# Softplus in one ScalarE pass, one state's decays made ahead, and samples written out, in a four-layer kernel with two selective scans

## The edit

Softplus becomes one activation per half from PSUM to SBUF, followed by a preload of the table set that holds exp and log. In layer 2 the decays of state 7 of every chunk go to an SBUF buffer, one unit earlier than the others. The loop over the samples is written out in every engine's program.

```diff
-                s.LE, s.TA, s.MK = (take(w) for _ in range(3))
+                s.EARLY = take(w)
...
+            def early(s, u):
+                return u % SN == 7
...
# every engine's program
-            with e.Fori(0, B) as b:
+            for b in range(B):
...
# GpSimd, layer 3
-                def sum_dt(c):
-                    e.wait_ge(S.dt_steps, 2 * c + 2)
-                    e.wait_ge(S.softplus, 6 * c + 6)
-                    nc.gpsimd.tensor_tensor(S.DT[c % 2], S.DT[c % 2], S.LE, ADD).then_inc(S.dt_made, 1)
...
# TensorE, layer 2
-            def sum_dt2(g, h):
-                mm(bank(7 - h), EYE, S2.DT[g % 2][:, ch(h)], True, False)
-                mm(bank(7 - h), EYE, S2.MK[:, ch(h)], False, False)
-                mm(bank(7 - h), EYE, S2.LE[:, ch(h)], False, True).then_inc(S2.dt_summed, 1)
...
# ScalarE, layer 2 (the six parts of softplus2 and copy_dt2 are gone)
+            def exp_and_log():
+                e.preload_act_table_set("natural_log_exp_and_others")
+
+            def softplus2(g):
+                e.wait_ge(S2.dt_raw, 2 * g + 2)
+                if g >= 2:
+                    e.wait_ge(S2.decay, 2 * SN * (g - 1))
+                    e.wait_ge(S2.du_ready, g - 1)
+                for h in range(2):
+                    col = 2 * (g // NCH) + h
+                    act(S2.DT[g % 2][:, ch(h)], bank(7 - h), ACT.Softplus,
+                        bias=DTB2[:, col:col + 1]).then_inc(S2.dt_made, 1)
+                exp_and_log()
...
-                    if u >= 2:
+                    if u >= 2 and not S.early(u):
...
+                    if S.early(u) and u >= SN:
+                        e.wait_ge(S.scanned, u - SN + 1)
                     for h in range(2):
                         col = (2 * k + h) * SN + n
-                        act(bank(S.banks(u)[h]), S.DT[u // SN % 2][:, ch(h)], ACT.Exp,
+                        o = S.EARLY[:, ch(h)] if S.early(u) else bank(S.banks(u)[h])
+                        act(o, S.DT[u // SN % 2][:, ch(h)], ACT.Exp,
                             scale=AN2[:, col:col + 1]).then_inc(S.decay, 1)
...
-                    if u + 1 < S.units:
+                    if u + 1 < S.units and not S.early(u + 1):
                         decays(u + 1)
+                    if u + 2 < S.units and S.early(u + 2):
+                        decays(u + 2)
...
-                        if n in (0, 3, 5, 6, 8):
-                            softplus2(g + 1, 1 + (0, 3, 5, 6, 8).index(n))
-                        if n in (10, 11):
-                            copy_dt2(g + 1, n - 10)
+                        if n == 6:
+                            softplus2(g + 1)
...
# ScalarE, layer 3 (three parts before, at n = 2, 3, 4; now at n = 3)
+                def softplus(c):
+                    e.wait_ge(S.dt_raw, c + 1)
+                    if c >= 2:
+                        e.wait_ge(S.decay, SN3 * (c - 1))
+                        e.wait_ge(S.du_ready, c - 1)
+                    act(S.DT[c % 2], raw, ACT.Softplus, bias=DTB3[:, 0:1]).then_inc(S.dt_made, 1)
+                    exp_and_log()
...
# VectorE
-            def log_small2(g):
-                e.wait_ge(S2.softplus, 10 * g + 8)
-                V.scalar_tensor_tensor(S2.both(S2.MK), S2.raw(), 13.0 / 16, S2.both(S2.MK), ADD, MUL).then_inc(S2.dt_steps, 1)
...
-                a, b, first = S.long(u), S.Q[u % 7], 2 * n
+                a, b, first = S.EARLY if S.early(u) else S.long(u), S.Q[u % 7], 2 * n
...
-                def log_small(c):
-                    e.wait_ge(S.softplus, 6 * c + 6)
-                    V.scalar_tensor_tensor(bank(6), bank(6), 13.0 / 16, S.E, ADD, MUL).then_inc(S.dt_steps, 1)
-                    e.wait_ge(S.dt_steps, 2 * c + 1)
-                    V.memset(SM[:, 12:13], 0.0)
-                    V.copy_predicated(S.LE, S.MK.bitcast(mybir.dt.uint32), bank(6)).then_inc(S.dt_steps, 1)
```

More of the change, by code:

```diff
@@ L188, in __init__ @@
                 s.DT, s.DU = ([take(NT) for _ in range(2)] for _ in range(2))
-                s.LE, s.E, s.MK, s.R = (take(NT) for _ in range(4))
+                s.R = take(NT)
                 s.BW = [take(2 * NT) for _ in range(4)]
@@ L199, in __init__ @@
                 s.dt_raw = sample_sem("s3_dt_raw")
-                s.softplus = sample_sem("s3_softplus")
-                s.dt_steps = sample_sem("s3_dt_steps")
                 s.dt_made = sample_sem("s3_dt_made")
@@ L286, in __init__ @@
                 s.dt_raw = sample_sem("s2_dt_raw")
-                s.softplus = sample_sem("s2_softplus")
-                s.dt_steps = sample_sem("s2_dt_steps")
-                s.dt_summed = sample_sem("s2_dt_summed")
                 s.dt_made = sample_sem("s2_dt_made")
@@ L343, in prepares @@
                 return sum(2 if v % NCH else 1 for v in range(g + 1))
-            def raw(s):
-                return PS[:, 6:8, :][:, ::-1, :]
+            def early(s, u):
+                return u % SN == 7
             def both(s, ap):
@@ L401, in program @@
         lim_set = sem("lim_set"); act_setup = sem("act_setup"); pe_setup = sem("pe_setup"); vec_ready = sem("vec_ready")
-        sample_done = sem("sample_done"); next_sample = sem("next_sample")
+        sample_done = sem("sample_done"); sample_begun = sem("sample_begun"); next_sample = sem("next_sample")
         first_loaded = sem("first_loaded"); x_loaded = [sem(f"x_loaded{i}") for i in range(4)]; spec_loaded = sample_sem("spec_loaded")
@@ L493, in _ @@
                            h_reluV, spec_loaded]
-            past_layer2 = [S2.rows_ready, S2.rows_copied, S2.rows_stored, S2.dt_raw, S2.softplus, S2.dt_steps, S2.dt_made,
-                           S2.dt_summed, S2.prepared, S2.seamed,
+            past_layer2 = [S2.rows_ready, S2.rows_copied, S2.rows_stored, S2.dt_raw, S2.dt_made, S2.prepared, S2.seamed,
                            S2.du_ready, S2.decay, S2.drive, S2.scanned, S2.carried, S2.weighed_dve, S2.weighed_pool,
@@ L537, in sample @@
             def sample(ap, b):
-                return ap[bass.ds(b, 1), :, :].rearrange("o p l -> (o p) l")
+                return ap[b]
             for i in range(4):
@@ L571, in meet @@
             e.wait_ge(next_sample, b + 1)
+            e.sem_inc(sample_begun, 1)
         @block.gpsimd
@@ L672, in block3 @@
                         if n == 6 and S.has(c + 1):
-                            sum_dt(c + 1)
                             make_du(c + 1)
@@ L906, in steps2 @@
                 mm(bank(7 - h), DTW2[32:32 + RANK, at:at + P], S2.R[32:32 + RANK, :]).then_inc(S2.dt_raw, 1)
-            def sum_dt2(g, h):
-                e.wait_ge(S2.softplus, 10 * (g + 1))
-                e.wait_ge(S2.dt_steps, g + 1)
-                mm(bank(7 - h), EYE, S2.DT[g % 2][:, ch(h)], True, False)
-                mm(bank(7 - h), EYE, S2.MK[:, ch(h)], False, False)
-                mm(bank(7 - h), EYE, S2.LE[:, ch(h)], False, True).then_inc(S2.dt_summed, 1)
             def scan2():
@@ L929, in scan2 @@
                     g, n = u // SN, u % SN
[L930 to L934, removed]
+                    if g + 1 == KDIR * NCH:
                         project_z(n)
@@ L981, in block2 @@
                             steps2(0, h)
-                    if j == 4:
-                        for h in range(2):
-                            sum_dt2(0, h)
                     if j == 5:
@@ L1057, in project_x @@
                 def project_x(j):
-                    e.wait_ge(S.dt_steps, 2 * min(j + 2, NCH))
+                    e.wait_ge(S.dt_made, min(j + 2, NCH))
                     mm(bank(6), W23[:, :], xn_mid(j)).then_inc(x2_proj, 1)
@@ L1065, in rows @@
                     if j >= 1:
-                        e.wait_ge(S.dt_steps, 2 * j)
+                        e.wait_ge(S.dt_made, j)
                     if j >= 2:
@@ L1291, in split2 @@
                 act(S2.R[0:40, :], bank(7)[0:40, :], ACT.Copy).then_inc(S2.rows_copied, 1)
[L1293 to L1325, removed]
@@ L1327, in copy_dt2 @@
-            def copy_dt2(g, h):
-                e.wait_ge(S2.dt_summed, 2 * g + h + 1)
-                act(S2.DT[g % 2][:, ch(h)], bank(7 - h), ACT.Copy).then_inc(S2.dt_made, 1)
+            def exp_and_log():
[10 more added lines that the diff above has]
+                exp_and_log()
@@ L1407, in scan2 @@
                 decays(0)
-                softplus2(1, 0)
                 for u in range(S.units):
                     g, n = u // SN, u % SN
-                    if u + 1 < S.units:
+                    if u + 1 < S.units and not S.early(u + 1):
                         decays(u + 1)
+                    if u + 2 < S.units and S.early(u + 2):
+                        decays(u + 2)
                     if n == 2 and g:
@@ L1426, in scan2 @@
                             split2(g + 2)
-                        if n == 15:
-                            softplus2(g + 2, 0)
                     if u + 2 < S.units and S.of(u + 2)[1]:
@@ L1435, in scan2 @@
                 take_y(KDIR * NCH - 1)
```

(14 more changed lines are left out.)

## The program it belongs to

```
delta = softplus(dt @ dt_proj_w.T + dt_proj_b)
h     = exp(delta * A) * h + (delta * u) * B     # for each channel and state, along the sequence
y     = sum over states of h * C
```

## Baseline

| | |
|---|---|
| median of 3 runs | 36,871.66 us (36,847.74 to 36,881.73) |
| profiled execution: its span | 36,882.7 us |
| instructions | 298,078 |
| VectorE busy | 31,959.7 us, 87% |
| TensorE busy | 31,182.5 us, 85% |
| GpSimd busy | 28,596.0 us, 78% |
| ScalarE busy | 24,679.3 us, 67% |
| DMA of instructions (two queues) | 9.67 and 10.94 MB |
| load of a quarter of x, 512 KB | 4.2 us from issue to landing, median |

### One profiled run, no edit

How to read it: one execution, slowest core, us unless ns; L and a number is a source line. 1 busy time by engine, 2 the same in 40 slices (tenths; PEclk the granted TensorE clock), 3 DMA queues, 4 the chain that set the end, 5 groups by cost and what they waited for, 6 DMA issues and landing times. The chain is left out here.

```text
span 36882.7 us, 298078 instructions
## 1 busy us (share of the span) xinstructions
PE 31182.5 (85%) x69732; PEld 12933.9 (35%) x69732; DVE 31959.7 (87%) x22739; ACT 24679.3 (67%) x46805; POOL 28596.0 (78%) x13244
## 2 busy tenths in 40 slices
PE   8888888888888888888888888888888888888888
PEld 3333333333333333333333333333333333333333
DVE  8969889698896988969889798896988969889698
ACT  6757667576675766757667576675766757667576
POOL 6949869498694986949869497694976949769497
PEclk9999999999999999999999999999999999999999
DMA  3424434244342443424434244342433424434244
GB/s 118 164 96 163 143 115 164 95 164 143 117 164 96 164 143 116 163 95 164 143 116 164 97 164 142 117 164 95 164 140 119 164 95 164 141 119 163 96 164 140
DMA packets 1387462, 5030.81 MB, mean 136 GB/s; under 512 B 164272, under 2 KB 165816, under 8 KB 1381440
## 3 DMA queue, kind: packets, MB, share of 16 engines
q1 hardware_dynamic: 1385536, 5010.20, 39.1%
HBM read 4938.25 MB, written 71.30 MB: 136 GB/s over the span
## 5 line engine op out<-in xcount | busy, mean ns | idle before, releaser
L712 PE MATMUL PS<-WORK,CST 128*128 128x512 f32 x37568 | 18564.5, 641 | 3435.7 <-POOL WORK L612 1542.5
L601 POOL TENSOR_TENSOR WORK<-WORK,XN 128x1024 f32<-128x1024 f32 x7024 | 16408.1, 2363 | 252.3 <-ACT BIG L1157 252.3
L712 PEld LDWEIGHTS PS<-WORK,CST 128*128 128x128 f32 x37568 | 7456.4, 204 | 14479.7 <-issue 11148.6
L1157 ACT ACTIVATE PS<-WORK,AN 128x512 f32<-128x512 f32 x17408 | 11314.4, 680 | 936.3 <-DVE WORK L1779 200.4
L1772 DVE TENSOR_TENSOR_SCAN PS<-PS,HST,WORK 128x1024 f32<-128x1024 f32 x4224 | 9905.0, 2345 | 171.8 <-ACT PS L1157 160.8
L1772 DVE TENSOR_TENSOR_SCAN WORK<-PS,HST,WORK 128x1024 f32<-128x1024 f32 x1920 | 4497.6, 2343 | 30.8 <-ACT PS L1157 30.8
L1157 ACT ACTIVATE WORK<-HST,WORK,AT 128x1 f32<-128x1 f32 x6144 | 2329.4, 379 | 1864.6 <-POOL WORK L601 1824.6
L1779 DVE TENSOR_TENSOR WORK<-PS,WORK 128x1024 f32<-128x1024 f32 x2624 | 3214.0, 1225 | 90.5
L682 POOL MEMSET XN<- 128x66 f32 x32 | 4.9, 153 | 4018.5 <-DVE SM L1650 3833.9
L612 POOL TENSOR_TENSOR WORK<-WORK,CWIDE 128x1024 f32<-128x1024 f32 x1296 | 3063.0, 2363 | 13.3 <-DVE WORK L1772 13.3
L712 PE MATMUL PS<-QLAST,CST 128*128 128x512 f32 x4672 | 2523.5, 667 | 580.7 <-POOL QLAST L612 307.7
(11 more groups left out here) (186 smaller groups left out, 34655.9 us busy)
## 6 DMA issues: line engine op xcount, KB each, us to landing
XN<-xbc_rows SPq DMA_DIRECT2D x4096, 512.0 KB, 3.7
WORK<-xbc_rows SPq DMA_DIRECT2D x2816, 512.0 KB, 4.4
CWIDE<-xbc_rows SPq DMA_DIRECT2D x2304, 512.0 KB, 3.8
BIG<-in_spec_dram SPq DMA_DIRECT2D x32, 2048.0 KB, 12.0
X<-in_x_dram SPq DMA_DIRECT2D x68, 512.0 KB, 4.2
xbc_rows<-L0S SPq DMA_DIRECT2D x512, 64.0 KB, 3.4
out_dram<-X SPq DMA_DIRECT2D x64, 512.0 KB, 4.0
xbc_rows<-WORK SPq DMA_DIRECT2D x128, 32.0 KB, 1.6
```

What stands on the lines that cost most here:

```text
L601: nc.gpsimd.tensor_tensor(S.both(S.Q[u % 7]), S.both(S.DU[u // SN % 2]), S.wide(S.BW, u).unsqueeze(1).to_broadcast([P, 2, NT]), MUL).then_ ...
L712: return nc.tensor.matmul(o, w, r, start=start, stop=stop)
L1157: return nc.scalar.activation(o, i, f, **k)
```

## A guess before measuring

GpSimd, with almost no idle time, was taken to bound layer 2's scan, most of every sample. Gains of 5 + 4 + 1 + 3 = 13 us per sample, times 16, about 210 us, gave 36,660 us, range 36,400 to 36,860.

## Timing with the edit

The kernel now needs 2.0% more time.

The changed kernel takes 37,587.24 us (median of 4 runs, 37,573.13 to 37,598.71) against 36,861.82 us of the kernel before (4 runs, 36,847.74 to 36,881.73): 1.0198 times as long, 95% interval 1.0184 to 1.0213. It is slower by 725 us, 45 us per sample. The profiled execution's span is 37,580.6 us.

A forecast was written before the change was run, and what follows sets the result against it.

The forecast's parts named there:

- The bound of layer 2's scan: Layer 2's scan: GpSimd, about 52 us per chunk, sets its length; reliefs of other engines give 5 us per sample.
- what the decays made early cost: Layer 2's scan: decays made early bridge one state, 3.6 us of VectorE work, while ScalarE is closed; no cost was counted.
- The way to the other side: Layer 2's scan: closed ScalarE delays decays 1 us per chunk, GpSimd waits; 640 us lost, 37,300 us; chance of slower 0.11.
- The terms outside layer 2's scan: Gains per sample: 4 us at layer 3's ramp, 1 ahead of layer 2's scan, 3 between samples.
- Ahead of layer 3's scan: Layer 3: the shorter chain to the first step helps the ramp, 4 us per sample.
- ahead of layer 2's: Ahead of layer 2's scan: the same shorter chain to the first step gains 1 us per sample.
- at a sample's end: Between samples: VectorE idles 9.5 us; written-out samples can save up to 4.5 us of it, 3 taken.

## Afterwards

### Why the prediction was wrong

**The main cause of the measured 725 us.** In layer 2 the change has one scan per chunk read its decays from SBUF instead of PSUM. Such a scan, with both inputs in SBUF, and GpSimd's multiplications from SBUF cannot run at the same time, and GpSimd is the engine that sets the pace of this scan. With the decays back in PSUM and all else as changed the kernel took 36,497 us against 37,587: this part costs 1,090 us, and everything else in the change wins 355 (the kernel before took 36,852 us in the same set of runs). Scans measured by themselves, ahead of the first sample, took 2.2 us each from PSUM and from SBUF with GpSimd idle. With GpSimd multiplying, those from PSUM stayed at 2.2 us and those from SBUF took 4.36 us, and GpSimd's instructions grew from 2.34 to 4.32 us beside them.

The Trainium skill states this rule in "SBUF — State Buffer", section "Who interferes with whom": "A DVE instruction with two SBUF inputs contends with a GpSimd instruction that reads SBUF". The measured pair, 4.36 and 4.32 us with both inputs in SBUF and 2.2 and 2.34 us with one in PSUM, agrees.

**The bound of layer 2's scan: right.** The prediction said that GpSimd with about 52 us of work per chunk sets the pace, so that the softplus passes taken from the other engines are mostly hidden. With the decays all in PSUM and the rest as changed this scan fell from 1,648.4 to 1,644.2 us per sample, 4.2 us, where 5 had been taken.

**The step that failed: what the decays made early cost.** The prediction took them as a help only ("the decays made early bridge one state"), and priced the scan that reads them (state 7's, one in 16) like every other. Measured, it took 6.1 us instead of 2.34, and with GpSimd's wait behind it cost 67.5 us per sample: 1,080 us that the sum did not have. The diff showed it: the scan's first input changes from a PSUM pair to a buffer in WORK, where its second input lies already, and GpSimd was busy for 99 of 100 us. Once GpSimd was found to have no slack, the next question should have been what in the change can make it stand still.

**The way to the other side: right in form, wrong in cause.** It had ScalarE, closed by table loads and softplus passes, hold up the decays and GpSimd wait with them, for 37,300 us. ScalarE is closed for 3.9 us per chunk as said (two table loads of 1.28 us, two passes), but with no decays made ahead VectorE waited for them only 32.6 us in 1,200, GpSimd stayed busy for 99.5 of 100 us, and the kernel was faster than before (36,497 us). What was meant to bridge the closed stretch was itself the loss. The way's price was also counted over 40 chunks per sample, of which only 32 are in layer 2, where GpSimd sets the pace.

**The terms outside layer 2's scan: all in the right direction, too small.** Ahead of layer 3's scan the change won 4.9 us per sample for 4 taken, ahead of layer 2's 5.6 for 1, at a sample's end 4.4 for 3, and behind layer 2's scan and in layer 1 the traces show another 4.8 that weren't in the sum (up to 2.3 of them may be variation between executions: by so much those two stages were shorter in another trace of the kernel before, in which only scans ahead of the first sample were added). Samples written out, with nothing else changed, gave 87 us. That is why the change without its early decays came to 36,497 us and not to the forecast 36,660; it lies inside the range, which the whole change doesn't.

### What to carry to other kernels

Where GpSimd works beside VectorE, look at each VectorE instruction for how many of its tensor inputs lie in SBUF: moving one operand from PSUM to SBUF can make two busy engines exclude each other though neither got any more work. Price it as about one instruction's length taken from the engine without slack (here, for a scan of 2.3 us, 2.1 us per chunk for the first such scan and 1.7 for a second one added to it), not as the time that the blocked instruction shows. And before a wait is bridged, see whether it reaches the engine that sets the pace.

### What the runs showed of the hardware that had not been expected

- A VectorE scan of 128 x 1024 with both inputs in SBUF took 2.2 us beside an idle GpSimd, 4.36 us when the two took turns, and in the kernel 6.0 us on average over all 512 (up to 7.6), where in 456 of them GpSimd ended one instruction and ran one more ahead of the waiting scan. The profile counts the blocked time as busy, on either engine: VectorE showed 99% in 100 us in which it ran 51 instructions instead of 56.
- A switch of ScalarE's tables showed 1.28 us and nothing more. The timeline of the changed kernel:

```profile
5738.20 0.17 ACT L1130 ACTIVATE HST<-PS 128x2 f32<-128x2 f32 x1 [0.58 <-DVE WORK L1702]
5738.39 1.28 ACT L1130 ACT_TABLE_LOAD   x1
5739.69 1.27 ACT L1130 ACTIVATE WORK<-PS,DTB 128x512 f32<-128x512 f32 x2
5740.97 1.28 ACT L1268 ACT_TABLE_LOAD   x1
5742.27 0.39 ACT L1130 ACTIVATE QLAST<-HST,QLAST,AT 128x1 f32<-128x1 f32 x1
```

The Trainium skill, "ScalarE: Activation LUTs", section "What ACT_TABLE_LOAD costs", gives 1,283 ns for the load and a drain of 1,380 ns with it, 2.66 us for a switch. The load agrees; the drain does not show here: both neighbours begin or end within 0.02 us of it, so a switch cost about 1.3 us, and the measurement decides.
- With only the samples written out, and no loop left in any engine's program, the two instruction queues moved 9.26 and 9.78 MB instead of 9.67 and 10.94 MB, and the kernel was 87 us faster: no cost of fetching the longer program shows.
